# Choices of groups 0 to 11 of the first routing, made inside the first attention's loop

### What does this kernel compute?

```python
def _L0_ffn_ref(x, gate_weight, w1, b1, w2, b2):
    B, S, D = (8, 2048, 128)              # for the gate's sizes only: x is 64 images x 65 tokens x 128
    E, DFF, CAPACITY = 16, 128, 2
    k = Sx // num_experts * CAPACITY       # 65 // 16 * 2 = 8 tokens for each expert of an image
    logits = jnp.einsum('bsd,de->bse', x, gate_weight)
    affinity = jax.nn.softmax(logits, axis=-1).transpose(0, 2, 1)
    gating, index = jax.lax.top_k(affinity, k)
    x_in = jnp.take_along_axis(x[:, None, :, :], index[..., None], axis=2)
    h = jax.nn.gelu(jnp.einsum('bekd,edh->bekh', x_in, w1) + b1[None, :, None, :])
    x_e = jnp.einsum('bekh,ehd->bekd', h, w2) + b2[None, :, None, :]
    ...
h = tokens(x)
h = layernorm(h + L0_attn(h))
h = layernorm(h + L0_ffn(h))
h = layernorm(h + L1_attn(h))
h = layernorm(h + L1_ffn(h))
```

### What does the change do?

Groups 0 to 11 get their softmax, their turn and their choice inside the attention: VectorE takes the peak and the sum, ScalarE the exponential, TensorE turns the 65x64 shares of one group (one transpose a trip), and VectorE takes the eight largest and their places, two trips after the logits (the last of these groups in the drain). Their places and gates are stored to DRAM from the drain. The routing block does the same work as before for groups 12 to 15 alone (two tiles where there were eight), reads the places in three pieces (0 to 3 and 4 to 11 at its start, ahead of the expert weights on the same queue; 12 to 15 once stored), and makes the picks of groups 0 and 1, then 2 to 11, around the late choice. TensorE's and VectorE's hardware loops begin at trip 4 instead of 2. The semaphores of the first attention are cleared and freed in the second attention's block instead of at the end.

```diff
 EXPERTS0, TOP = 16, 8
+EARLY = GROUPS - 4
...
             sp.dma_start(R.lag_rows, wide(kernel[:, :].unsqueeze(1), [P, TOKENS, 2 * TOKENS - 1])).then_inc(R.lags_saved, 16)
+            sp.wait_ge(S.routed, 2 * EARLY)
+            rows = lambda a: a.rearrange("(g p) k -> p g k", p=HALF)[:, 0:EARLY, :]
+            sp.dma_start(rows(R.places), R.early_place[:, :, :]).then_inc(R.early_saved, 16)
+            sp.dma_start(rows(R.gates), R.early_best[:, :, :]).then_inc(R.early_saved, 16)
             sp.wait_ge(R.lags_saved, 16)
+            sp.wait_ge(R.early_saved, 32)
...
             pe.wait_ge(S.wmade, 33)
-            for g, i, p in pipeline(pe, 3, GROUPS - 2):
+            def turn_gates(p, bank=turned_gates):
+                nc.tensor.transpose(bank, probs[p][:, :, :].rearrange("t b e -> t (b e)"),
+                                    T("ident", TOKENS)[:, 0:TOKENS]).then_inc(S.gate_turned, 1)
+
+            for g, i, p in pipeline(pe, 3, GROUPS - 2, 4):
                 flat = ht[p][:, :, :].rearrange("p b t -> p (b t)")
...
                     wait_past(pe, S.log_saved, g - 1)
+                    wait_past(pe, S.gate_copied, g - 3)
                     scores_of_group(nc, g + 1, seq, qt, kt, S)
...
                         pe.wait_ge(S.v_ready, g + 2)
+                    if exists(g - 3):
+                        pe.wait_ge(S.gate_probs, g - 2)
                     pe.wait_ge(S.probs_ready, g + 1)
...
                 embed_next(3)
+                if exists(g - 3):
+                    turn_gates(1 - p)
                 if exists(g + 2):
...
             pe.wait_ge(S.kt_ready, n + 1)
+            pe.wait_ge(S.gate_copied, n - 4)
             scores_of_group(nc, n, seq, qt, kt, S)
...
             pe.wait_ge(S.shifted, 3 * n + 3)
+            pe.wait_ge(S.gate_probs, EARLY)
+            turn_gates((EARLY - 1) % 2, late_turned)
             output(n - 1, 2)
...
             values_of_image(nc, 1, at, vs[1], banks[7])
+            pe.wait_ge(S.gate_copied, EARLY)
             tail(n - 2)
...
-            def save_logits(g):
+            def save_logits(g, p=0):
                 dve.wait_ge(S.tail_done, g + 1)
-                nc.vector.tensor_copy(R.logits[:, g, :], late_logits if last(g + 1) else logit_bank).then_inc(S.log_saved, 1)
+                own = R.logits[:, g - EARLY, :] if isinstance(g, int) and g >= EARLY else gates[p][:, :, :].rearrange("t b e -> t (b e)")
+                nc.vector.tensor_copy(own, late_logits if last(g + 1) else logit_bank).then_inc(S.log_saved, 1)
+
+            over = lambda a: wide(a.unsqueeze(2), [TOKENS, GI, EXPERTS0])
+
+            def shift_gates(g, p):
+                dve.wait_ge(S.log_saved, g + 1)
+                nc.vector.tensor_reduce(gate_sums[:, 0, :], gates[p][:, :, :], AX.X, ALU.max).then_inc(S.gate_peak, 1)
+                dve.wait_ge(S.gate_peak, g + 1)
+                nc.vector.tensor_tensor(gates[p][:, :, :], gates[p][:, :, :], over(gate_sums[:, 0, :]),
+                                        ALU.subtract).then_inc(S.gate_shifted, 1)
+
+            def normalise_gates(g, p):
+                dve.wait_ge(S.gate_exp, g + 1)
+                nc.vector.tensor_reduce(gate_sums[:, 1, :], gates[p][:, :, :], AX.X, ALU.add).then_inc(S.gate_total, 1)
+                dve.wait_ge(S.gate_total, g + 1)
+                nc.vector.reciprocal(gate_sums[:, 2, :], gate_sums[:, 1, :]).then_inc(S.gate_inverse, 1)
+                dve.wait_ge(S.gate_inverse, g + 1)
+
+                wait_past(dve, S.gate_turned, g - 1)
+                nc.vector.tensor_tensor(probs[p][:, :, :], gates[p][:, :, :], over(gate_sums[:, 2, :]),
+                                        ALU.mult).then_inc(S.gate_probs, 1)
+
+            def keep_place(g):
+                dve.wait_ge(S.place_found, g + 1)
+                nc.vector.tensor_copy(R.early_place[:, g, :], place[:, :]).then_inc(S.routed, 1)
+
+            def find_places(g, bank=turned_gates):
+                dve.wait_ge(S.gate_turned, g + 1)
+                nc.vector.tensor_copy(aff[:, :], bank).then_inc(S.gate_copied, 1)
+                dve.wait_ge(S.gate_copied, g + 1)
+                if exists(g - 1):
+                    keep_place(g - 1)
+                nc.vector.max(best[:, :], aff[:, :]).then_inc(S.best_found, 1)
+                dve.wait_ge(S.best_found, g + 1)
+                nc.vector.tensor_copy(R.early_best[:, g, :], best[:, :]).then_inc(S.routed, 1)
+                nc.vector.max_index(place[:, :], best[:, :], aff[:, :]).then_inc(S.place_found, 1)
...
             dve.wait_ge(S.v_cleared, 2)
-            for g, i, p in pipeline(dve, 3, GROUPS - 2):
+            for g, i, p in pipeline(dve, 3, GROUPS - 2, 4):
                 if exists(g + 1):
...
                     centre(g - 1)
+                if exists(g - 2):
+                    shift_gates(g - 2, p)
                 if exists(g + 2):
...
                     normalise(nc, dve, g + 1, e[1 - p], total, inv, S)
+                if exists(g - 2):
+                    normalise_gates(g - 2, p)
                 if exists(g - 1):
-                    save_logits(g - 1)
+                    save_logits(g - 1, 1 - p)
+                if exists(g - 3):
+                    find_places(g - 3)
                 if exists(g + 3):
...
             residual(n - 1, 2)
+            find_places(EARLY - 1, late_turned)
+            keep_place(EARLY - 1)
             scale(n - 2)
...
                     square(g - 1)
+                if exists(g - 2):
+                    act.wait_ge(S.gate_shifted, g - 1)
+                    nc.scalar.activation(gates[p][:, :, :], gates[p][:, :, :], ACT.Exp).then_inc(S.gate_exp, 1)
+                if exists(g - 1):
                     root(g - 1)
...
-        TILES = IMAGES * EXPERTS0 // P
+        LATE = (GROUPS - EARLY) * GI
+        TILES = LATE * EXPERTS0 // P
         FIRST = 4
+        PIECES = ((0, FIRST), (FIRST, EARLY), (EARLY, GROUPS))
         banks = [ctx.enter_context(nc.psum_tensor(f"r_bank{i}", [P, 512], F32)) for i in range(8)]
-        S = named_semaphores(R.ctx, nc, "r_", "step shifted exp_done probs turned best saved loaded loaded_rest read "
+        S = named_semaphores(R.ctx, nc, "r_", "step shifted exp_done probs turned best saved loaded loaded_rest loaded_last read "
                   "picked gathered stored adapt bv_spread value_bias padded")
...
         D = lambda name: R.data[:, DATA[name][0]:DATA[name][0] + DATA[name][1]]
-        peak, total = sb("peak", [TOKENS, IMAGES]), sb("r_total", [TOKENS, IMAGES])
+        peak, total = sb("peak", [TOKENS, LATE]), sb("r_total", [TOKENS, LATE])
         aff = sb("aff", [P, TILES, TOKENS])
...
-            over = lambda a: wide(a[:, :].unsqueeze(2), [TOKENS, IMAGES, EXPERTS0])
+            over = lambda a: wide(a[:, :].unsqueeze(2), [TOKENS, LATE, EXPERTS0])
             then(nc.vector.tensor_reduce(peak[:, :], logits, AX.X, ALU.max))
...
+            def pick_tokens(g):
+                for first, end in PIECES:
+                    if first == g:
+                        dve.wait_ge(loads[PIECES.index((first, end))], 16)
+
+                wait_past(dve, S.gathered, g - 3)
+                nc.vector.tensor_scalar(pick[g % 4][0:TOKENS, :], place_all[:, g, :], T("iota_p", TOKENS), None,
+                                        ALU.is_equal).then_inc(S.picked, 1)
+
+            dve.wait_ge(S.padded, 4)
+            pick_tokens(0)
+            pick_tokens(1)
             dve.wait_ge(S.turned, 1)
             for t in range(TILES):
-                nc.vector.tensor_copy(aff[:, t, :], banks[t // 4][:, t % 4 * TOKENS:(t % 4 + 1) * TOKENS]).then_inc(S.step, 1)
+                nc.vector.tensor_copy(aff[:, t, :], banks[0][:, t * TOKENS:(t + 1) * TOKENS]).then_inc(S.step, 1)
             count[0] += TILES
...
             nc.vector.tensor_copy(placef[:, :, :], place[:, :, :]).then_inc(S.best, 1)
+            for g in range(2, EARLY):
+                pick_tokens(g)
             blend_of_branches(nc, dve, R, small, then, S, banks[3])
-
-            dve.wait_ge(S.padded, 4)
-            for g in range(GROUPS):
-                dve.wait_ge(S.loaded if g < FIRST else S.loaded_rest, 16)
-
-                wait_past(dve, S.gathered, g - 3)
-                nc.vector.tensor_scalar(pick[g % 4][0:TOKENS, :], place_all[:, g, :], T("iota_p", TOKENS), None,
-                                        ALU.is_equal).then_inc(S.picked, 1)
+            for g in range(EARLY, GROUPS):
+                pick_tokens(g)
             dve.wait_ge(S.turned, 2)
...
         def _(sp):
+            flat_places = R.places.rearrange("(g n) k -> g (n k)", g=GROUPS)
+
+            def load(n):
+                first, end = PIECES[n]
+                sp.dma_start(place_all[:, first:end, :], wide(flat_places[first:end].unsqueeze(0),
+                                                              [TOKENS, end - first, GI * P])).then_inc(loads[n], 16)
+
+            load(0)
+            load(1)
```

(32 more changed lines are left out.)

### What did one profiled run look like?

One profiled execution on the slowest core, in us unless ns is written; L12 is line 12 of the kernel. 1 busy time (PEld: TensorE's weight loads), 2 busy tenths in 40 slices (PEclk: granted clock), 3 DMA queues, 4 the chain that ended last, 5 costly groups with the idle time before them and its releaser, 6 DMA issues. The chain is left out here.

```text
span 716.8 us, 20735 instructions
## 1 busy us (share of the span) xinstructions
PE 571.3 (80%) x8461; PEld 475.6 (66%) x8461; DVE 474.5 (66%) x903; ACT 337.3 (47%) x871; POOL 249.7 (35%) x251
## 2 busy tenths in 40 slices
PE   1999999999999999786249979966799999972013
PEld 1778888888888888675147469865677777761012
DVE  4176676777777777754724657755798888945883
ACT  0012444444444444544216348820688887865610
POOL 6243444444443333320102206642355555530001
PEclk9999999999999999978569999988899999985555
DMA  9454333323333379400350077000000000001210
GB/s 370 171 193 166 119 112 123 116 122 134 134 134 134 134 185 140 52 2 2 118 126 1 1 100 133 8 1 1 2 5 1 0 0 0 3 3 48 71 30 4
DMA packets 35988, 57.38 MB, mean 80 GB/s; under 512 B 19536, under 2 KB 32960, under 8 KB 33376
## 3 DMA queue, kind: packets, MB, share of 16 engines
q1 hardware_dynamic: 35842, 56.60, 27.9%
q0 software_dynamic: 96, 0.07, 0.0%
HBM read 50.12 MB, written 6.54 MB: 79 GB/s over the span
## 5 line engine op out<-in xcount | busy, mean ns | idle before, releaser
L388 PE MATMUL a_bank<-a_x,a_tok_w 128*128 128x256 f32 (+1 forms) x608 | 150.4, 390 | 15.8 <-DVE a_ht L635 15.8
L388 PEld LDWEIGHTS a_bank<-a_x,a_tok_w 128*128 128x128 f32 (+1 forms) x608 | 113.3, 192 | 37.4 <-issue 21.1
L749 POOL TENSOR_TENSOR a_qp<-a_cosine,a_swapped 128x260 f32<-128x260 f32 x16 | 15.1, 944 | 176.2 <-DVE a_swapped L583 176.2
L130 POOL TENSOR_TENSOR a_qt<-a_qp,data 128x512 f32<-128x512 f32 x64 | 73.3, 1177 | 2.1 <-POOL a_qp L749 1.7
L288 ACT ACTIVATE a_at<-a_bank 65x256 f32<-65x256 f32 x128 | 38.9, 390 | 24.9 <-PE a_bank L265 24.9
L562 DVE SCALAR_TENSOR_TENSOR a_ht<-a_bank,data 128x256 f32<-128x256 f32 x16 | 7.7, 483 | 64.8 <-PE a_bank L388 64.8
L1176 POOL TENSOR_TENSOR base<-h_tok,bias 65x512 f32<-65x512 f32 x16 | 30.2, 1893 | 38.6 <-ACT h_tok L1159 38.5
L1556 POOL TENSOR_TENSOR b_e<-b_e,b_inv 128x585 f32<-128x585 f32 (+1 forms) x32 | 35.5, 1110 | 22.2 <-DVE b_inv L1406 22.2
L265 PE MATMUL a_bank<-a_mix,a_e 64*65 64x64 f32 x1024 | 38.5, 227 | 2.4 <-ACT a_at L288 2.4
L201 ACT ACTIVATE a_e<-a_e 128x390 f32<-128x390 f32 (+1 forms) x48 | 24.1, 510 | 32.2 <-DVE a_e L181 32.1
L265 PEld LDWEIGHTS a_bank<-a_mix,a_e 64*65 64x65 f32 x1024 | 34.1, 140 | 6.2 <-issue 3.9
(11 more groups left out here) (268 smaller groups left out, 1454.4 us busy)
## 6 DMA issues: line engine op xcount, KB each, us to landing
a_x<-in_x SPq DMA_DIRECT2D x16, 2304.0 KB, 7.9
lag_rows<-a_kernel SPq DMA_DIRECT2D x1, 4192.5 KB, 39.9
lags<-lag_rows SPq DMA_DIRECT2D x1, 2112.5 KB
out<-e_plain SPq DMA_DIRECT2D x16, 130.0 KB
expert_weights<-in_w SPq DMA_DIRECT2D x2, 1024.0 KB, 6.1
lags<-lag_rows SPq DMA_DIRECT2D x1, 2047.5 KB
base<-places SPq DMA_DIRECT2D x1, 1560.0 KB
a_tok_w<-in_tok_w SPq DMA_DIRECT2D x1, 1152.0 KB, 6.4
```

The costliest lines, as they stand in the source:

```text
L130: nc.gpsimd.tensor_tensor(qt[:, b * BLOCKS * P:(b + 1) * BLOCKS * P].rearrange("p (c h i) -> p c h i", i=qb, h=HEADS), wide(by_image[:, b, ...
L388: mm = nc.tensor.matmul(banks[0][:, 0:GP], w[0:rows, k * DIM:(k + 1) * DIM], x[p][0:rows, k * GP:(k + 1) * GP], start=(k == 0), stop=(k == ...
```

### How fast was the old version?

| | |
|---|---|
| median of 3 runs | 719.04 us (717.06 to 719.79) |
| profiled execution | 718.69 us |
| its span in the trace | 716.8 us |
| TensorE busy in the span | 571.3 us (80%) |
| VectorE busy | 474.5 us (66%) |
| ScalarE busy | 337.3 us (47%) |
| GpSimd busy | 249.7 us (35%) |

### What was predicted before the run?

In the routing stretch TensorE and VectorE were taken to mostly wait; in the attention's loop TensorE was the limit. The sum was 719 - 15 (routing stretch) + 2 (loop) + 1 (drain) = 707 us, range 701 to 714 us.

### What happened to the run time?

New time over old: 0.9842, so faster.

The changed kernel took 705.36 us (median of 5 runs, 703.16 to 712.94) against 719.04 us before; the ratio is 0.9842, with a 95% interval of 0.9808 to 0.9875. The profiled execution was the longest of the five: 712.94 us, with a span of 711.0 us.

A forecast was written before the change was run, and what follows sets the result against it.

The forecast's parts named there:

- 15 us less in the routing stretch: Routing stretch: early places already in DRAM let picks run from about 350 us, ending the stretch near 372 us, 15 us saved.
- 2 us more in the attention's loop: Attention's loop: TensorE, the limit there, gains one transpose a trip, at most 0.16 us, 2 us over the trips.
- 1 us more in its drain: Attention's drain: a later start of the last scores and one more choice, about 1 us more.
- the store of the late places: Routing stretch: ready by 352 us, but landing only near 361 us if the queue serves in order.
- The last four groups: End of the routing stretch: four groups gathered at 1.1 us each after the last load, with closing reads ending near 372 us.
- store and first load: Routing stretch: took 6.4 us before, the basis for putting the last load's landing near 366 us.
- a queue that serves in order: Routing stretch: the condition under which the late store waits behind early loads and expert weights, landing near 361 us.
- places that are in DRAM when the block starts: Routing block: places of groups 0 to 11 load from near 345.5 us; picks run from about 350 us, groups 4 to 11 from 355.
- VectorE absorbed it: Attention's loop: ten small VectorE operations, estimated 2.2 us a trip, should fit in its 3.4 us idle before each token write.
- The strongest rival: Attention's loop: inserted chains delay TensorE's mixing or logits 1.5 us a trip, 18 us over twelve, giving 722 us; slower: 0.07.

### Why the prediction held in its time, and what its account left out

The prediction was 707 us (701 to 714): 15 us less in the routing stretch, which is counted here from the start of the routing block to the first expert product, 2 us more in the attention's loop and 1 us more in its drain. The kernel took 705.4 us, and 706.7 us when it was run again.

The main cause of the gain is that TensorE's gather waits less for places that come back from DRAM. It began 19.3 us behind the start of the routing block before, and 5.4 and 5.2 us behind it after, in two profiles; its pause ahead of the fifth group fell from 3.35 to 0.58 and 0.47 us, while a pause of 3.2 and 3.1 us ahead of the last four groups is new. The routing stretch took 41.6 us before and 28.4 and 28.0 us after: 13.2 and 13.6 us less, where the prediction had 15. No other part of the kernel was shorter than before in both profiles.

*How the stretch ends.* The prediction had the store of the late places (groups 12 to 15) ready by 352 us, landed near 361, their load landed near 366 and the end of the stretch near 372. In the profile of the second run the store was issued at 351.7, the load at 361.5, the first pick from it came at 365.9 and the closing copy at 372.2 us. Two sizes inside this were off. The last four groups were put at 1.1 us each and took 5.5 us, 1.4 us each, behind their pause; and store and first load took 6.6 us before (from the end of the choice at 358.0 to the first pick at 364.6 us), not 6.4. The block of this run also began 1.0 us earlier than the one before, so the matching ends hold 13.6 us of gain and not 15. The condition that the prediction named, a queue that serves in order, was tested: with the 2 MB of expert weights issued behind the late places instead of ahead of them, the 8 KB store landed in 3.6 instead of 9.8 us, the stretch fell to 22.7 us and the time to 699.6 us. The Trainium skill, "DMA: Bandwidth & Descriptors", section "Queues, rings and completion order", says that each DMA engine takes the descriptors of a ring in their order; this trace agrees, 9.8 against 3.6 us.

*What carried the gain.* Here the prediction's account was incomplete. It put the saving down to places that are in DRAM when the block starts, so that picks run from 350 us. The runs show three parts. The smaller choice of the routing block, with the work in the attention but with all loads behind the late choice and in two pieces, brought the stretch from 41.6 to 37.9 us, and no time at all: ratio 1.0004 (0.9983 to 1.0025). Cutting its second load, 1560 KB for twelve groups, into 1040 and 520 KB brought the stretch to 30.9 us and the time to 710.1 us, a ratio of 0.9864. Loading the early places ahead of the choice brought it to 28.4 and 28.0 us, and ratios of 0.9842 and 0.9853, whose intervals overlap with that of 0.9864.

The cut of the load is the step that the prediction left out. The kernel before with that cut alone had a stretch of 36.8 us and a ratio of 0.9921 (0.9894 to 0.9948), a third to a half of the measured gain. Cut and smaller choice together gave 10.7 us of the stretch, more than the 4.8 and 3.7 us that each gave alone. The early loads, which the prediction had at the centre, brought only 2.5 to 2.9 us, because they and the expert weights hold up the late store: it landed in 3.1 us without loads of places ahead of it and in 9.8 us with them. With the weights issued last the store landed in 3.6 us, and the stretch of 22.7 us was 8.2 us shorter than the 30.9 us without early loads. So the early loads are worth about 8 us, and the order of the queue takes most of it away.

The reason for what the cut brings is the pause before the fifth group. With the load in one piece TensorE stood 3.35 us in the kernel before, and 3.69 us with the smaller choice; with the cut it stood 0.23 us in the former and not at all in the latter. Behind a pause the granted clock lay between its two levels on average (0.58 of full speed, so mostly 1.2 GHz, over 6.4 us with the smaller choice in two pieces) and then at 1.00 (2.4 GHz), so a pause cost more than its own length: the twelve groups behind it took 12.6 us in the kernel before and 13.6 us with the smaller choice, against 11.0 us where the cut had removed the pause from the kernel before. The Trainium skill, "TensorE: Matmul & The Clock Gate", Part 1, says that the clock has these two states and follows how busy the array has been; the windows of this gather agree, with 0.58 and 1.00.

*The attention.* The loop was to cost 2 us and the drain 1 us. Between the third and the sixteenth token write the loop's inserted work costs 1.0 us, by the kernel that leaves the work out (242.4 against 243.4 us); against the kernel before it is 0.3 us. VectorE absorbed it as forecast: its idle time before the token write fell from 3.44 to 1.36 us. The price of the drain is small beside its spread: the same drain took 49.4 to 57.2 us in five profiles, with mean granted clocks of 0.91 to 0.78 in it. At like clocks the attention without this work took 53.2 and 53.4 us (0.80) and 49.7 us (0.88), and with it 54.8 us (0.79) and 49.4 and 50.5 us (0.91), so an estimate from these profiles is 0 to 1.6 us. The strongest rival, 1.5 us a trip and 722 us, did not happen.

*What the sum left out.* From the first expert product to the end the kernel took 329.4 us before and 331.9 and 331.6 us after, 2.3 to 2.5 us more, in stages that the change hardly touches. The moving average's products took 17.9 and 18.0 instead of 16.6 us, and over 20 us a little behind them the granted clock was 0.57 instead of 0.73. The changed kernel clears semaphores ahead of the moving average, but the kernel before with only its load cut clears nothing there and took 330.7 us, and the changed kernel with its weights last does clear them and took 329.5 us; so the cause of these 2 us stays open. That the sum came out near is in part luck: an attention that cost less than forecast (the routing block started at 344.8 us in the second run, at 345.9 us before) made up for these 2 us and for a stretch that gave about 1.5 us less.

### What carries over to other kernels?

When work is moved early, look for the wait that ends last behind it: here the smaller choice bought nothing (ratio 1.0004) until the load behind it was cut so that its first part arrived before the engine ran dry (0.9864). A small store that others wait for should be issued ahead of large loads that nobody needs yet: here that was worth 7 us (706.7 against 699.6 us). Compare stages between marks, and over several executions, before a difference in one profile is put down to a change.

### What did the runs show of the hardware?

With 2 MB of loads ahead of it on the same queue an 8 KB store landed in 9.8 us, and in 3.6 us with them behind it, although the two have nothing to do with each other. Pauses of TensorE of 3.35 and 3.69 us inside the gather cost another 1.6 and 2.6 us behind them (twelve groups in 12.6 and 13.6 instead of 11.0 us), at a mean clock of 0.70 and 0.58 over the first 5.6 and 6.4 us. At the exit of the attention's hardware loop TensorE stood 0.6, 0.9, 1.2 and 2.2 us in four of five profiles of the same attention with nothing that the profile shows to wait for. The length of this pause does not order the drains behind it: behind 0.6 us the granted clock from 300 to 315 us was 0.66 and the drain took 54.8 us, behind 1.2 us it was 1.00 and the drain took 50.5 us. What does go with the drain's 49.4 to 57.2 us is the mean granted clock over it, 0.91 to 0.78.
